# Products of the identity with itself, written into unread banks, in the gaps of TensorE at the starts and ends of four stages

## The chip, the cores and the metric

The kernel runs on one core of a Trainium2 chip, in one launch. The metric is the device time of an execution in microseconds. Three runs of the kernel before took 2521.31, 2522.30 and 2523.49 us; their median is 2522.3 us.

The engines have short names here: PE is TensorE, which multiplies matrices, DVE VectorE, ACT ScalarE, POOL GpSimd, and SP SyncE, which issues most transfers. PEld is the loading of PE's weights.

## The reference

Two layers on x of 4 x 1024 tokens of 256 channels, each with a sequence part and a mixture of experts, each on layer-normed x and added to it:

```python
def _L0_ffn_ref(x, gate_w, gate_b, w1, b1, w2, b2):
    logits = jnp.einsum('bsd,ed->bse', x, gate_w) + gate_b
    probs = jax.nn.softmax(logits, axis=-1)
    topk_vals, topk_idx = jax.lax.top_k(probs, K)
...
def _L1_ffn_ref(x, gate_w, w1, w2):
    cap = int(EXPERT_CAPACITY * T / E)
    scores = jnp.einsum('BTC,CE->BTE', x, gate_w)
    probs = jax.nn.softmax(scores, axis=-1)
    probs_et = jnp.transpose(probs, (0, 2, 1))
    top_p, top_idx = jax.lax.top_k(probs_et, cap)
    xin = jnp.take_along_axis(x[:, None, :, :], top_idx[..., None], axis=2)
    h = jax.nn.gelu(jnp.einsum('BElC,ECH->BElH', xin, w1), approximate=False)
...
x = x + _L0_attn_ref(_layernorm(x, axis=-1), ...)
x = x + _L0_ffn_ref(_layernorm(x, axis=-1), ...)
x = x + _L1_attn_ref(_layernorm(x, axis=-1), ...)
x = x + _L1_ffn_ref(_layernorm(x, axis=-1), ...)
```

`_L0_attn_ref` is a selective state-space scan, `_L0_ffn_ref` sends each token to its two best of eight experts, `_L1_attn_ref` is causal attention with low-rank projections, and in `_L1_ffn_ref` each of eight experts chooses its 256 best tokens of each batch.

## The kernel before

Every part is written as stages, and a stage is one block with an instruction list of its own for each engine. The lists of a block run side by side and wait on semaphores. At the end of a block all five engines meet at a barrier, and only then the next block begins. What an engine does inside a block comes in the order in which the code has it; no scheduler stands between. The 4096 tokens lie in 32 tiles of 128.

The stages in the order of time: the state-space layer; routing to two experts (`route_top2`, from 1016.96 us of the profiled span); its experts (`experts_top2`, PE busy from 1053.35 to 1326.69); normalisation and projection for attention (`norm_project`, from 1335.46); attention (from 1452.22); its output projection; choosing and the second experts (`choose_experts`, from 1976.94 to the end).

In `route_top2` DVE finds each token's two experts, PE multiplies their membership with a triangular and an all-ones matrix for the ranks (L1490, L1491), and a long chain of small DVE steps makes slots of them. Then, in five steps of tiles (8, 8, 8, 4, 4), DVE makes one-hot rows, ACT makes marks of them, and PE adds their products in one bank (L1497). DVE turns that bank into the list `ids` of rows to gather, its last instruction there (L1482). In `experts_top2` POOL gathers rows by that list (L1538), PE transposes them (L1564) and multiplies them with two weights (L1575, L1586).

In `norm_project` eight chunks of 512 tokens are normalised, transposed (`turn_rows`, L1807), projected down and up (`project_low`, L1816; `project_up`, L1824), turned by the rotary angles on DVE and POOL, transposed per head (`turn_heads`, L1834) and stored in three parts by ACT, DVE and SP.

In `choose_experts` a search of 15 digits runs between DVE and PE (L2809). Then come for the first expert the ranks (`ranks(0)`, L2816 and L2817), one-hots on DVE, and lists of rows in two pairs of batches (L2894). POOL gathers the rows and meanwhile the ranks of the other seven experts are made (`ranks(1)`). PE turns the rows (`turn`, L2840), multiplies them with the first weight (`up`, L2853), and after each quarter of it makes one batch of the next expert's list (`lists`, L2829), which waits for DVE's one-hots (L3057).

`ident` is the 128x128 identity in f32. `PS` is PE's accumulator of eight banks of 128x512.

## Time and profile before

| | us |
|---|---|
| median of the runs before | 2522.3 |
| the profiled execution's own time | 2521.95 |
| its span | 2520.2 |
| PE busy | 2234.5 |
| DVE busy | 1766.6 |
| ACT busy | 1330.9 |
| POOL busy | 1379.6 |

The span is the stretch that the trace covers, from the first instruction to the last. The mean granted clock of PE in it is 0.949 of the full one. A "busy" PE counts the modelled end of each product, so that it reads higher than the work in it. The chain of waits that ended last is nothing but PE in its larger part: 16% of the span by PE within the last stage, and 4% of "issue", time in which nothing that the profile shows was waited for.

### The profile page before, as it was taken

To read this page: it belongs to the slowest core of one execution; us is meant where nothing else is said; L and a number is where in the kernel's file an instruction comes from. 1 tells how busy PE (TensorE), PEld (TensorE's weight loads), DVE (VectorE), ACT (ScalarE), POOL (GpSimd) and SP (SyncE) were. 2 spreads that over 40 slices of the span, in tenths; PEclk is the share of its full clock that TensorE was granted. 3 is DMA by queue.
4 is the path that set the end of the run, shared out by engine and by line. 5 is a ranking of instruction groups with operands and counts; after the bars stand their busy time and mean duration, and the time that the engine had idled before them with its cause. 6 is when DMAs were issued, how large, how long until landed. Compare 5 with 4: busy or idle time off the path is not lost. (4 is left out here: it accounts for less than half of the span.)

```text
span 2520.2 us, 34686 instructions
## 1 busy us (share of the span) xinstructions
PE 2234.5 (89%) x11166; PEld 1307.6 (52%) x11167; DVE 1766.6 (70%) x2686; ACT 1330.9 (53%) x2549; POOL 1379.6 (55%) x1040
## 2 busy tenths in 40 slices
PE   8895988988988989499995689999998469999998
PEld 3342444544544545499993434433444336666666
DVE  6997999999999998655555789989895751111100
ACT  5777887787787786322223536666665211111110
POOL 1545999899899896277765413333333123334332
PEclk9997999999999999699997879999999779999999
DMA  5357346026026022644447624333322613333322
GB/s 167 144 195 246 107 140 201 17 84 200 18 84 201 17 67 74 206 71 72 71 62 161 133 53 79 74 77 70 76 55 57 201 37 72 71 68 74 72 50 26
DMA packets 160819, 248.95 MB, mean 99 GB/s; under 512 B 33233, under 2 KB 105745, under 8 KB 160530
## 3 DMA queue, kind: packets, MB, share of 16 engines
q1 hardware_dynamic: 131394, 208.02, 27.5%
q0 software_dynamic: 29280, 39.11, 9.6%
q8 instruction: 77, 1.26, 0.2%
q14 instruction: 68, 0.56, 0.1%
HBM read 161.08 MB, written 90.57 MB: 100 GB/s over the span
## 5 line engine op out<-in xcount | busy, mean ns | idle before, releaser
L1263 POOL TENSOR_TENSOR scan_hC<-scan_h,scan_c_all 128x1024 f32<-128x1024 f32 x256 | 612.4, 2415 | 65.1 <-DVE scan_h L1118 64.0
L1118 DVE TENSOR_TENSOR_SCAN scan_h<-scan_dA,banks 128x1024 f32<-128x1024 f32 x224 | 504.5, 2276 | 21.9 <-ACT scan_dA L1040 13.3
L893 PE MATMUL banks<-scan_hC,all_ident 128*128 128x512 f32 x1024 | 488.4, 601 | 26.4 <-DVE scan_xc L1125 26.4
L2394 ACT ACTIVATE attn_pt<-banks 128x1024 f32<-128x1024 f32 (+3 forms) x384 | 291.3, 812 | 169.8 <-PE banks L2342 167.9
L1033 ACT ACTIVATE scan_scaled<-mamba_duT,mamba_bT 128x128 f32<-128x128 f32 x1024 | 313.7, 390 | 20.4 <-PE banks L870 20.0
L2285 POOL TENSOR_SCALAR_AFFINE_SELECT attn_pt<-attn_pt 128x256 f32<-128x256 f32 x256 | 102.7, 407 | 330.7 <-ACT attn_pt L2394 328.0
L893 PEld LDWEIGHTS banks<-scan_hC,all_ident 128*128 128x128 f32 x1024 | 185.6, 192 | 180.2 <-issue 130.1
L3111 DVE TENSOR_TENSOR ffn_y<-banks,ffn_gates 128x512 f32<-128x512 f32 x32 | 22.1, 692 | 334.7 <-PE banks L2869 328.0
L3158 POOL DMA_INDIRECT out<-ffn_y,ffn_ids x64 | 105.3, 1645 | 270.4 <-DVE ffn_y L3111 260.7
L2416 DVE TENSOR_REDUCE attn_m_lo<-banks 128x1 f32<-128x512 f32 (+3 forms) x368 | 225.2, 655 | 28.5 <-PE banks L2307 22.0
L2307 PE MATMUL banks<-attn_K,attn_Q 96*128 96x512 bf16 (+3 forms) x768 | 233.0, 340 | 6.9 <-DVE attn_mask L2406 5.9
L2853 PE MATMUL banks<-ffn_xgT,ffn_w 128*128 128x512 f32 x512 | 229.1, 599 | 0.8 <-ACT ffn_xgT L2919 0.8
L2869 PE MATMUL banks<-ffn_w,ffn_hT 128*128 128x256 f32 x1024 | 228.6, 380 | 0.0
L2869 PEld LDWEIGHTS banks<-ffn_w,ffn_hT 128*128 128x128 f32 x1024 | 191.9, 190 | 28.5 <-issue 4.3
L2342 PE MATMUL banks<-attn_Q,attn_K 99*128 99x512 bf16 (+3 forms) x768 | 183.5, 327 | 1.4 <-ACT attn_pt L2394 1.2
L2926 ACT ACTIVATE ffn_hT<-banks 128x1024 f32<-128x1024 f32 x64 | 65.6, 1025 | 210.6 <-PE banks L2853 203.3
L870 PEld LDWEIGHTS banks<-all_ident,scan_scaled 128*128 128x128 f32 x1024 | 117.2, 143 | 103.5 <-DVE scan_h L1118 72.2
L2358 PE MATMUL banks<-attn_pt,attn_v_all 128*32 128x512 f32 (+3 forms) x1536 | 163.6, 498 | 0.8 <-POOL attn_pt L2285 0.6
L2307 PEld LDWEIGHTS banks<-attn_K,attn_Q 96*128 96x128 bf16 x768 | 73.1, 98 | 162.3 <-DVE attn_m_lo L2416 68.4
L1040 ACT ACTIVATE scan_dA<-mamba_dt,mamba_a_neg 128x1024 f32<-128x1024 f32 x112 | 127.6, 1147 | 54.3 <-DVE scan_h L1118 46.9
L870 PE MATMUL banks<-all_ident,scan_scaled 128*128 128x128 f32 x1024 | 139.7, 280 | 17.6 <-DVE scan_h L1118 16.2
L2853 PEld LDWEIGHTS banks<-ffn_xgT,ffn_w 128*128 128x128 f32 x512 | 96.1, 191 | 107.6 <-issue 106.9
(349 smaller groups left out, 3824.6 us busy)
## 6 DMA issues: line engine op xcount, KB each, us to landing
scan_c_all<-scratch_bc SPq DMA_DIRECT2D x64, 512.0 KB, 6.1
ffn_w<-in_e_w SPq DMA_DIRECT2D x16, 1024.0 KB, 5.4
attn_Q<-scratch_q SPq DMA_DIRECT2D x96, 128.0 KB, 4.1
scratch_x<-front_xc SPq DMA_DIRECT2D x8, 1024.0 KB, 5.6
scratch_z<-front_zs SPq DMA_DIRECT2D x8, 1024.0 KB, 7.3
scan_xc<-scratch_x SPq DMA_DIRECT2D x16, 512.0 KB, 3.8
scan_zs<-scratch_z SPq DMA_DIRECT2D x16, 512.0 KB, 4.7
scratch_o<-attn_ot SPq DMA_DIRECT2D x16, 512.0 KB
```

The costliest lines, as they stand in the source:

```text
L870: mm = pe.transpose(PS[:, (s % 2) * HALVES + half, i * P:(i + 1) * P], scaled[:, half * TPB // HALVES + i, :], ident[:, :])
L893: mm = pe.matmul(PS[:, YB + i, :], ident[:, :], hC[:, u % NHC, i * BANK:(i + 1) * BANK], start=s == 0, stop=s == NST - 1, skip_group_check ...
L1033: op = act.activation(scaled[:, t, :], duT[:, t, :], ACT.Copy, scale=bT[:, t, i:i + 1])
L1118: dve.tensor_tensor_scan(h[:, u % NH, :], decay, drive, 0.0, ALU.mult, ALU.add).then_inc(scanned, 1)
L1263: pool.tensor_tensor(hC[:, u % NHC, :], h[:, u % NH, :], c_all[:, s, :], ALU.mult).then_inc(hC_done, 1)
L2307: mm = pe.matmul(PS[:, k % NSB, at:at + width], Q[0:KR, kv, j0 + z, tile * P:(tile + 1) * P], K[0:KR, kv, k0:k0 + width], start=True, stop ...
L2342: mm = pe.matmul(PS[:, ST + 2 * pair + z, 0:BANK - lo], K[:, kv, kb * P:(kb + 1) * P], Q[:, kv, 2 * pair + z, h * BANK + lo:(h + 1) * BANK ...
L2358: mm = pe.matmul(PS[j * VW:(j + 1) * VW, OB, lo:BANK], v_all[:, b * KB + kb, kv, :], pt[:, (NSTEP * w + x) % 4, j, 0:BANK - lo], start=kb ...
L2394: act.activation(pt[:, at % 4, 2 * pair:2 * pair + 2, 0:width], PS[:, ST + 2 * pair:ST + 2 * pair + 2, 0:width], ACT.Exp, scale=HD ** -0.5 ...
L2416: dve.tensor_reduce(dst, PS[:, k % NSB, 0:nj * width].rearrange("p (j x) -> p j x", j=nj), AX, ALU.max).then_inc(piece_read, 1)
L2853: mm = pe.matmul(PS[:, HB + (hp % 2) * 2 + i, :], w1[:, s, k, (2 * hp + i) * P:(2 * hp + i + 1) * P], xgT[:, pr, k, :], start=k == 0, stop ...
L2869: mm = pe.matmul(PS[:, YB + z, hf * DM:(hf + 1) * DM], hT[:, pr, c, j * P:(j + 1) * P], w2[:, s, c, :], start=c == 0, stop=c == HC - 1, sk ...
```

## The change

A helper `keep_busy(pe, g, bank, count)` issues `count` products of `ident` with `ident` into a bank that nobody reads at that time; each overwrites the same 128 columns. They wait for nothing and signal nothing. It is called in PE's list of three stages:

- `route_top2`: 40 after the ranks, 4 ahead of the second to fifth step of marks, 26 behind the last, at the end of the block.
- `norm_project`: 48 ahead of the first transposes, 30 ahead of the last chunk's `turn_heads`, 26 behind it, at the end of the block.
- `choose_experts`: none within the search; 7 ahead of `ranks(0)`, 24 behind it, 7 ahead of the second pair of lists, 8 ahead of `ranks(1)`, 7 behind it, and 2 after each of the first two transposes.

Nothing else moves, and the other engines' lists are as they were.

```diff
--- before.py
+++ after.py
@@ -1359,7 +1359,7 @@
         block = ctx.enter_context(nc.Block())
         STEPS = [(0, 8), (8, 16), (16, 24), (24, 28), (28, NT)]
         TC = CH // P
-        WB, TB, IB = 3, 4, 2
+        WB, TB, IB, SPARE = 3, 4, 2, 7
 
         @block.sync
         def _(sp):
@@ -1489,7 +1489,10 @@
             m = member[:, :, :].rearrange("p t e -> p (t e)")
             pe.matmul(PS[:, WB, 0:NT * NE], before_b[:, :], m, start=True, stop=True)
             pe.matmul(PS[:, TB, 0:NT * NE], ones_b[:, :], m, start=True, stop=True).then_inc(ranks_psum, 1)
+            keep_busy(pe, g, SPARE, 40)
             for i, (first, last) in enumerate(STEPS):
+                if i:
+                    keep_busy(pe, g, SPARE, 4)
                 pe.wait_ge(lane_made, i + 1)
                 pe.wait_ge(marked, i + 1)
                 for t in range(first, last):
@@ -1498,6 +1501,7 @@
                                        marks[:, t, k, :, :].rearrange("p a b -> p (a b)"),
                                        start=(t, k) == (0, 0), stop=(t, k) == (NT - 1, TOPK - 1))
             mm.then_inc(found, 1)
+            keep_busy(pe, g, SPARE, 26)
 
 
 CENTRED = 4
@@ -1837,6 +1841,7 @@
                     mm.then_inc(t_psum, 1)
 
             pe.wait_ge(g["ident_in"], 16)
+            keep_busy(pe, g, LB, 48)
             turn_rows(0)
             loads.wait(pe)
             project_low(0)
@@ -1844,12 +1849,15 @@
             for q in range(NCH + 1):
                 if q < NCH:
                     project_up(q)
+                else:
+                    keep_busy(pe, g, XB, 30)
                 if q:
                     turn_heads(q - 1)
                 if q + 2 < NCH:
                     turn_rows(q + 2)
                 if q + 1 < NCH:
                     project_low(q + 1)
+            keep_busy(pe, g, XB, 26)
 
         @block.scalar
         def _(act):
@@ -2816,7 +2824,9 @@
                 pe.matmul(PS[:, EARLIER[q], 0:wide], before_b[:, :], both, start=True, stop=True)
                 pe.matmul(PS[:, WHOLE[q], 0:wide], ones_b[:, :], both, start=True, stop=True).then_inc(ranked, 1)
 
+            keep_busy(pe, g, YB, 7)
             ranks(0)
+            keep_busy(pe, g, LB, 24)
 
             def lists(e, b, first):
 
@@ -2889,15 +2899,20 @@
             pe.wait_ge(consts_in, 32)
             pe.wait_ge(vals_made, 2 * HALF)
             for b in range(BATCH):
+                if b == BH:
+                    keep_busy(pe, g, LB, 7)
                 pe.wait_ge(onehot_made, b + 1)
                 for i in range(TPB):
                     mm = pe.matmul(PS[:, YB + b // BH, b % BH * HALF * VALS:(b % BH + 1) * HALF * VALS], onehot[:, b % 2, i, :],
                                    vals[:, :, :, b * TPB + i, 0:1].rearrange("p h v e -> p (h v e)"),
                                    start=b % BH == 0 and i == 0, stop=i == TPB - 1, skip_group_check=True)
                 mm.then_inc(listed, 1)
+            keep_busy(pe, g, LB, 8)
             ranks(1)
+            keep_busy(pe, g, LB, 7)
             for k in range(KC):
                 turn(0, 0, k, True)
+                keep_busy(pe, g, LB, 2)
             pe.wait_ge(places_read, 2)
             for hp in range(UH):
                 up(0, 0, 0, hp, True)
@@ -3247,6 +3262,12 @@
         mamba_scan(nc, g, bc_parts, dram, for_scan, early, odd_rows, xn_rows, x_rows)
 
 
+def keep_busy(pe, g, bank, count):
+
+    for _ in range(count):
+        pe.matmul(g["PS"][:, bank, 0:P], g["ident"][:, :], g["ident"][:, :], start=True, stop=True)
+
+
 def top2_layer(nc, g, xn_rows, x_rows, odd_rows):
 
     with ExitStack() as whole:
```

In routing, PE's rows of the program, before (-) and now (+), at the end of the block; the rows L3268 are the added products, L1497 and L1500 the same line of marks:

```order
 L1491 MATMUL banks<-route_member,route_ones_b 128x256
-L1497 MATMUL banks<-route_marks,route_in_lane 128x144 x64
+L3268 MATMUL banks<-all_ident 128x128 x40
+L1500 MATMUL banks<-route_marks,route_in_lane 128x144 x16
+L3268 MATMUL banks<-all_ident 128x128 x4
...
+L1500 MATMUL banks<-route_marks,route_in_lane 128x144 x8
+L3268 MATMUL banks<-all_ident 128x128 x26
 L1326 UNCONDITIONAL_BRANCH
```

The 64 products of marks now stand in five pieces with four added ones between, and 26 stand between the last piece and the branch that ends the block.

POOL's rows of the changed program around the end of the same block, with the semaphores that its instructions wait for:

```order
L1394 MEMSET route_start 128x8
L1396 CAST route_before_b<-moe1r_before_p 128x128 [waits mamba_pick_made]
L1326 UNCONDITIONAL_BRANCH
L1539 UNCONDITIONAL_BRANCH [waits barrier_Pool_Activation_PE_DVE_SP_gather]
L1542 DMA ffn_xg<-scratch_xn_gates,moe_ids 128x264 x8
```

The eight gathers follow the barrier of all five engines, in whose count PE is one.

In the choosing stage, PE's rows behind the search, before:

```order
L2809 MATMUL banks<-choose_above,choose_ones_b 128x96 x120
L2816 MATMUL banks<-choose_member_b,choose_before_b 128x64
L2817 MATMUL banks<-choose_member_b,choose_ones_b 128x64
L2894 MATMUL banks<-moe_vals,ffn_onehot 128x10 x32
L2816 MATMUL banks<-choose_member_b,choose_before_b 128x448
L2817 MATMUL banks<-choose_member_b,choose_ones_b 128x448
L2840 MATMUL banks<-all_ident,ffn_xg 128x128 x8
L2853 MATMUL banks<-ffn_xgT,ffn_w 128x512 x4
```

And now:

```order
L2817 MATMUL banks<-choose_above,choose_ones_b 128x96 x120
L3268 MATMUL banks<-all_ident 128x128 x7
L2824 MATMUL banks<-choose_member_b,choose_before_b 128x64
L2825 MATMUL banks<-choose_member_b,choose_ones_b 128x64
L3268 MATMUL banks<-all_ident 128x128 x24
L2906 MATMUL banks<-moe_vals,ffn_onehot 128x10 x16
L3268 MATMUL banks<-all_ident 128x128 x7
L2906 MATMUL banks<-moe_vals,ffn_onehot 128x10 x16
L3268 MATMUL banks<-all_ident 128x128 x8
L2824 MATMUL banks<-choose_member_b,choose_before_b 128x448
```

Seven products now stand between the search's last product and the first rank, and 24 between the ranks and the first list.

## Rows read from the trace of the kernel before

**Rows 1.** the page: the granted clock in 40 equal slices, in tenths

```profile
PEclk9997999999999999699997879999999779999999
```

**Rows 2.** order of time, PE around routing: start, us, instruction [idle before <-releaser]

```profile
1036.39 2.08 PE L1497 MATMUL banks<-route_marks,route_in_lane 128*128 128x144 bf16 x16 [12.19 <-ACT route_marks L1385]
...
1053.35 0.66 PE L1564 MATMUL banks<-all_ident,ffn_xg 128*128 128x128 f32 x2 [5.73 <-DMA ffn_xg<-scratch_xn_gates,moe_ids]
...
1055.44 3.62 PE L1575 MATMUL banks<-ffn_xgT,ffn_w_own 128*128 128x128 f32 x16
...
1067.58 1.95 PE L1575 MATMUL banks<-ffn_xgT,ffn_w_own 128*128 128x128 f32 x16
...
1069.37 1.89 PE L1586 MATMUL banks<-moe_w,ffn_hidT 128*128 x8
```

**Rows 3.** the same view, all engines, where routing ends

```profile
1045.52 0.95 ACT L1385 ACTIVATE route_marks<-route_in_tile 128x144 bf16<-128x144 bf16 x4
...
1048.59 0.23 DVE L1482 SCALAR_TENSOR_TENSOR moe_ids<-route_id_f,route_empty 128x72 int32<-128x72 f32 x1
...
1050.10 1.19 POOL L1538 DMA_INDIRECT ffn_xg<-scratch_xn_gates,moe_ids  x1 [28.74 <-SPq L1509]
```

**Rows 4.** the same view, where the output projection ends

```profile
1976.01 0.66 PE L2558 MATMUL banks<-all_ident,oln_lt 128*128 128x128 f32 x4 [0.71 <-ACT oln_lt L2594]
...
1976.94 0.39 SPq L2785 DMA_DIRECT2D out<-all_X  x1
```

**Rows 5.** windows of a microsecond, PE: length, busy, granted clock, DMA share, GB/s

```profile
1050.00:1051.00 1.00, 0.00 (x0) 0.89 0.00 0
...
1061.00:1062.00 1.00, 1.00 (x10) 0.99 0.33 110
...
1443.00:1444.00 1.00, 0.05 (x1) 0.65 0.88 84
...
1446.00:1447.00 1.00, 0.78 (x4) 0.64 1.11 143
...
1450.00:1451.00 1.00, 0.00 (x0) 0.57 1.10 387
```

**Rows 6.** order of time, all engines, head of the attention projection

```profile
1335.46 1.28 ACT L1859 ACT_TABLE_LOAD   x1 [12.35 <-PEq L1509]
...
1346.05 1.94 PE L1807 MATMUL banks<-all_ident,proj_xn 128*128 128x128 f32 x8 [19.36 <-DVE proj_xn L2001]
...
1349.20 3.70 PE L1816 MATMUL banks<-proj_xnT,attn_w_low 128*96 128x512 f32 x4 [1.21 <-ACT proj_xnT L1863]
...
1351.22 2.17 POOL L2038 TENSOR_SCALAR proj_xn<-all_X,proj_rstd,proj_nmr 128x256 f32<-128x256 f32 x4
...
1354.42 1.53 PE L1824 MATMUL banks<-attn_w_up,proj_low 96*128 96x384 f32 x4
```

**Rows 7.** the same view, end of the projection and start of attention

```profile
1443.95 2.82 PE L1834 MATMUL banks<-all_ident,proj_rq 128*128 128x128 f32 x12 [6.03 <-DVE proj_rq L1991]
...
1450.89 0.67 SPq L1785 DMA_DIRECT2D scratch_k<-proj_parts  x1
...
1452.22 1.28 ACT L2394 ACT_TABLE_LOAD   x1 [3.25 <-PEq L1721]
...
1453.83 2.37 DVE L2416 TENSOR_REDUCE attn_m_lo<-banks 128x4 f32<-128x512 f32 x4 [1.22 <-PE banks L2310]
```

**Rows 8.** the same view, the choosing stage behind the search

```profile
2024.26 0.23 PE L2816 MATMUL banks<-choose_member_b,choose_before_b 128*128 128x64 bf16 x1 [1.80 <-DVE choose_member_b L3015]
...
2037.66 0.55 PE L2816 MATMUL banks<-choose_member_b,choose_before_b 128*128 128x448 bf16 x1 [2.28 <-DVE choose_member_b L3015]
...
2044.19 5.30 PE L2853 MATMUL banks<-ffn_xgT,ffn_w 128*128 128x512 f32 x8 [0.78 <-ACT ffn_xgT L2919]
...
2047.80 3.49 DVE L3057 TENSOR_TENSOR ffn_onehot<-ffn_lanes,moe_lane 128x1024 bf16<-128x1024 f32 x3
...
2049.32 0.36 PE L2829 MATMUL banks<-moe_vals,ffn_onehot 128*128 128x10 bf16 x8
```

## Prediction

> **What bounds the kernel now.** I read the page's clock line first: the granted clock of TensorE over 40 slices falls below nine tenths around the starts of stages [rows 1]. Then I took the order of time on PE at each place the change touches, to see how long PE is idle there and who releases it. The program is a string of stages, and in each one another engine leads: around routing, PE waits 12.19 us and 5.73 us for ScalarE and for gathered rows [rows 2]; at the head of the projection 19.36 us for VectorE [rows 6]; in the choosing stage for VectorE again [rows 8]. A faster PE clock is worth something only where PE itself is last, so each place is costed by the wait that ends last there.
>
> **Price of one added multiply.** It is a 128x128 f32 product that is no transpose, the same shape as L1575. The trace counts two matmuls for each such call: 8 calls a tile in the code, x16 in the rows. At the low clock x16 take 3.62 us, 0.226 us each; at the full clock the next group begins 1069.37 - 1067.58 = 1.79 us later, 0.112 us each [rows 2]. So one filler costs 0.224 us at the full clock and 0.452 us at the low one. These are the two bounds.
>
> **When the clock moves.** The granted clock of a microsecond's row, between 0.50 (1.2 GHz) and 1.00 (2.4 GHz), tells at what point in it the level changed. At the start of the experts PE stopped at 1053.35 - 5.73 = 1047.62 and the clock fell at 1050.78, 3.2 us later; at the end of the projection it fell at 1450.14, 3.4 us after work that ended at 1443.95 + 2.82 = 1446.77. The longest hold is 5.4 us: PE stopped at 1443.95 - 6.03 = 1437.92, and the clock fell at 1443.3. After dense work begins it rose in 2.8 us at the least (from 1443.95 to 1446.72) and in 5.6 us, nearly 6 with the transposes just ahead, at the most (1055.44 to 1061.0) [rows 2, 5, 7]. I take 4 us for a rise, near the middle, and 3.2 us for a fall, from the row of the place in question; the ends make the range.
>
> **The change, part by part.** 82 fillers go into routing, 104 into the projection, 57 into choosing.
>
> Routing, the first 40: they start when the ranks are done, at 1036.39 - 12.19 = 1024.2, and the marks are due at 1036.39 [rows 2]. With a rise after 4 us, 9 run cold and 31 warm: 4.0 + 31 x 0.224 = 10.9 us, to 1035.1. With the slowest rise, 6.0 + 27 x 0.224 = 12.0, to 1036.2. No delay. The four times 4 lie in gaps of a stage that ScalarE leads; 0.9 us each when warm. The last marks are ready at 1045.52 + 0.95 = 1046.47 [rows 3] and PE ends 1.15 us behind them now, some 0.6 us warm. VectorE's list of ids waits for PE there, but it has other work of its own almost until then, so I book nothing for that half microsecond; a gain of 0.5 is the bound.
>
> Routing, the last 26: these stand behind the last product and ahead of the end of the stage. The order of instructions shows POOL's first branch of the next stage waiting on the barrier of all five engines, so PE's arrival counts. PE would be through with the marks at about 1047.1 and with 26 x 0.224 = 5.8 us of fillers at 1052.9. Before, the last arrival was VectorE with the list of ids, at 1048.59 + 0.23 = 1048.82, and POOL's first gather followed at 1050.10 [rows 3]. That this barrier waits for PE's multiplies to be finished, and not only issued, is best seen at the end of the output projection: PE's last product there ends at 1976.01 + 0.66 = 1976.67 and the next stage begins at 1976.94 [rows 4]. With 0.2 for the last product's own latency the gather is issued 1052.9 + 0.2 - 1048.82 = **4.3 us later**. It takes 1053.35 - 1050.10 = 3.25 us from there to the first transpose [rows 2, 3], so this comes at about 1057.6, 4.5 us after the last filler. That is longer than 3.2 us, so the clock has fallen again, and the experts start cold, as before. Before, the rise took 6 us there; with 4 us it costs half of the difference less, about -0.9. Routing: **+3.4 us**, from +1.0 (the clock holds over 4.5 us, so about 3 us of the 6 cold ones are given back, and a little) to +10 (below).
>
> The Trainium skill (TensorE: Matmul & The Clock Gate, Why this matters for your kernels) warns against idle gaps between bursts, since the clock then returns to its low level. By that rule the last 26 give the experts nothing, as in the sum above; the fall after 3.2 us agrees, the hold of 5.4 us does not.
>
> Projection, 48 at the head: the stage's engines begin at 1335.46, and the first transpose is due at 1346.05 [rows 6]. With a rise after 4 us: 4.0 + 39 x 0.224 = 12.7, to 1348.2, so the transposes start 2.2 us late. But they take half of 1.94, ScalarE's copy 1.1 us with its waits, and the low product half of 3.70. That ends near 1352.3, where it ended at 1352.9. Then come the second chunk's transposes, and these wait for POOL's normalised rows, 1351.22 + 2.17 = 1353.39. The up product thus starts at about 1353.9 in place of 1354.42 [rows 6]: **-0.5**, from -0.6 to +0.5 with the slowest rise and a later start.
>
> Projection, 30 and 26 at the end: PE is free at 1437.9. 30 x 0.224 = 6.7 us end at about 1444.6, and the last transposes were due at 1443.95 [rows 7]. They start 0.6 late, run in 1.4 instead of 2.82 and end near 1446.0 rather than 1446.77. What follows them moves by about -0.8, so SP's last store, which ended the stage at 1450.89 + 0.67 = 1451.56, ends near 1450.8. PE, though, has 26 x 0.224 = 5.8 us behind the transposes and arrives at about 1451.8: PE is now the last at this barrier too, **+0.2**. The attention then starts warm. Its first reduction waits 1.22 us for PE, of which cold products are most, and after that VectorE runs on its own pace [rows 7]: **-0.4**, from 0 to -2.
>
> Choosing: the search's last product is done at 2024.26 - 1.80 = 2022.46. Its last issue is a little earlier; I take 2022.3. The clock is low through the search, so the 7 fillers cost 7 x 0.43 to 0.452 = 3.0 to 3.2 us, to about 2025.3, and the ranks were due at 2024.26 [rows 8]: **+1.0** on VectorE's chain, which waits for them. The 24 behind them need 5.4 us warm and 7.0 with four microseconds' rise counted from 2022.3. They end near 2031.3, when the second batch's marks come (now a microsecond later), so they cost nothing. Later ones lie in gaps. What VectorE gets back is the cold products in its chain: the wide rank products of 0.55 us, of which half is the bound, and a little of the short list products: together **-0.6**, from 0 [rows 8]. The up product, 5.30 us now, will take 3.4. But its successor waits for VectorE's one-hot, made from 2047.80 on, and PE was through just as it came (2049.32) [rows 8]. So PE waits there and its gain is lost. From there on PE leads to the end, and the stage's shift is VectorE's: **+0.4**.
>
> Sum: 3.4 - 0.5 + 0.2 - 0.4 + 0.4 = +3.1 us. The profiled execution took 2521.95 us, of which the span is 2520.2; it is 0.35 under the median of the runs, 2522.3. So 2525.05 in its terms and **2525.4 us** as a median.
>
> **Rivals.** First, the last 26 don't hold the barrier: PE's queue runs ahead and PE arrives while they still run. The gather then starts within 0.6 us of before, the fillers cover the wait for it, and the experts start warm: 6 us cold become 3. Routing gives -3, the rest -0.3 without the +0.2, and the time is about 2519. Against it stands the stage start 0.27 us after the end of PE's last product [rows 4]; for it, that only four short products were queued there.
>
 No row shows the queue.
>
> Second, slower: the clock falls in the gaps among the rounds of marks, in spite of the four times 4. A round of 16 products and 4 fillers then needs 2.08 + 1.8 = 3.9 us [rows 2], more than ScalarE takes to make the marks, the last marks are done some 3.9 us late, and the 26 start cold: 4.0 + 17 x 0.224 = 7.8. Together 3.9 + 2.0 + 4.3 = +10 in routing instead of +4.3, and 2531 in all. It decides if the clock is low when the second round begins. For it speaks that the marks ran at the low clock through all their rounds before; against it, that the 40 leave the clock high and no gap is then longer than 2 us.
>
> Third, the rise takes 6 us everywhere, so that the fillers do little of what they are for: routing 4.3 without the -0.9, head +0.5, end of the projection +0.2, attention 0, choosing +1.0: +6.0, 2528.3 as a median.
>
> **How the numbers follow.** A step of 0.2%, 5 us, is what a measurement of this kernel can tell from no change: 2517.3 to 2527.3. The likeliest case has 0.55 and spreads from 2523 to 2528, the first rival 0.16, the second 0.19, the third 0.10. Faster needs the first rival and a warm start of the attention worth 2 us more: 0.07. Slower is the second rival, most of the third and a tenth of the forecast's: 0.33. Same: 0.60. The range, 2518.5 to 2532, reaches to the first rival and takes in the second.
>
> **What would show it.** Right: POOL's first gather of the experts near 1054.4 and idle before it released by PE; PE idle for over 4 us before the first transposes, which run at the low clock; the projection's barrier ended by PE; the ranks of the choosing stage a microsecond late behind 7 slow fillers. Wrong: the gather still near 1050 while fillers run, or L1575's first x16 at 1.8 us.

## The result and the profile after

The changed kernel takes 2528.89 us as a median of 13 runs, the kernel before 2523.38 in the same comparison: a ratio of 1.0021 with a 95% interval of 1.0014 to 1.0029, or 5.3 us, between 3.5 and 7.3. That is slower, and right at the 0.2% that the prediction calls measurable. The forecast was 2525.4, that is 3.1 more than before. The profiled execution took 2530.98 us, its span 2528.9; so this trace is 2.1 us over the median.

PE's row of the page and the granted clock in the 40 slices, after:

```profile
PE 2287.6 (90%) x11652; PEld 1363.8 (54%) x11653; DVE 1770.2 (70%) x2686; ACT 1327.0 (52%) x2549; POOL 1377.3 (54%) x1040
PEclk9997999999999999899998889999999689999999
```

PE has 486 more products (two for each added one) and 53 us more of busy time, and against [rows 1] the clock is higher in four slices and lower in one. The span is 8.7 us longer all the same. Where that arises is read in the order of time. The first round of marks, routing's end and the experts' start, after (columns: start, duration, engine, line, operation, tiles, in brackets the idle time before and its releaser):

```profile
1036.17 1.16 PE L1500 MATMUL banks<-route_marks,route_in_lane 128*128 128x144 bf16 x16 [0.74 <-ACT route_marks L1385]
...
1046.42 0.66 PE L1500 MATMUL banks<-route_marks,route_in_lane 128*128 128x144 bf16 x8
1046.92 6.02 PE L3268 MATMUL banks<-all_ident 128*128 128x128 f32 x52
1048.30 0.23 DVE L1482 SCALAR_TENSOR_TENSOR moe_ids<-route_id_f,route_empty 128x72 int32<-128x72 f32 x1
1053.98 1.19 POOL L1542 DMA_INDIRECT ffn_xg<-scratch_xn_gates,moe_ids  x1 [32.94 <-SPq L1513]
1057.16 0.66 PE L1568 MATMUL banks<-all_ident,ffn_xg 128*128 128x128 f32 x2 [4.21 <-DMA ffn_xg<-scratch_xn_gates,moe_ids]
1058.94 3.62 PE L1579 MATMUL banks<-ffn_xgT,ffn_w_own 128*128 128x128 f32 x16
```

The list of ids is done at 1048.53, as early as in [rows 3]; but the gather starts at 1053.98, 1.04 us behind the end of the 52 added rows, where it started at 1050.10. PE is then idle for 4.21 us, and the first 16 products take 3.62 us as in [rows 2]. Single microseconds around it (the stretch and its length, busy time of PE, PEld, DVE, ACT and POOL, then the granted clock, the DMA's share and GB/s):

```profile
1055.00:1056.00 1.00, 0.00 (x0) 0.00 (x0) 0.69 (x1) 0.00 (x0) 0.69 (x2) 1.00 0.16 38
1056.00:1057.00 1.00, 0.00 (x0) 0.00 (x0) 0.00 (x0) 0.00 (x0) 0.69 (x2) 0.72 0.28 97
1057.00:1058.00 1.00, 0.66 (x2) 0.29 (x2) 0.00 (x0) 0.08 (x1) 0.81 (x1) 0.50 0.50 135
1063.00:1064.00 1.00, 1.00 (x9) 1.00 (x9) 0.72 (x3) 0.38 (x1) 0.85 (x1) 0.87 0.39 106
```

The clock (1.00 for 2.4 GHz, 0.50 for 1.2) falls at 1056.44, 3.5 us after the last added product and 0.7 before it is wanted. The head and the end of the projection, after, and the attention's first reduction:

```profile
1338.18 13.33 PE L3268 MATMUL banks<-all_ident 128*128 128x128 f32 x96 [8.59 <-PEq L1513]
1339.12 2.31 SPq L1769 DMA_DIRECT2D all_X<-scratch_x_rows  x1
1351.35 1.04 PE L1811 MATMUL banks<-all_ident,proj_xn 128*128 128x128 f32 x8
1353.69 1.32 POOL L2037 DMA_DIRECT2D all_X<-scratch_odd_rows  x1 [2.35 <-DMA all_X<-scratch_x_rows]
1355.10 2.17 POOL L2046 TENSOR_SCALAR proj_xn<-all_X,proj_rstd,proj_nmr 128x256 f32<-128x256 f32 x4
1357.88 1.46 PE L1828 MATMUL banks<-attn_w_up,proj_low 96*128 96x384 f32 x4
...
1448.98 5.97 PE L3268 MATMUL banks<-all_ident 128*128 128x128 f32 x52
1453.89 1.20 SPq L1789 DMA_DIRECT2D scratch_k<-proj_parts  x1
1455.75 1.28 ACT L2402 ACT_TABLE_LOAD   x1 [4.12 <-PEq L1725]
1456.97 1.29 DVE L2424 TENSOR_REDUCE attn_m_lo<-banks 128x4 f32<-128x512 f32 x2 [0.83 <-PE banks L2318]
```

The stage starts 2.68 us late (1338.14 against 1335.46 in [rows 6]), the up product 3.46 late, the attention 3.53 late (1455.75 against 1452.22 in [rows 7]). POOL's normalised rows start 16.96 us into the stage, where it was 1351.22 - 1335.46 = 15.76. At the end PE's 26 (to 1454.95) and SP's last store (to 1455.09) end together; the attention starts 0.66 us behind the store, as it did before (1452.22 against 1451.56 in [rows 7]). The choosing stage, after:

```profile
2028.66 3.32 PE L3268 MATMUL banks<-all_ident 128*128 128x128 f32 x14
2031.77 0.26 PE L2824 MATMUL banks<-choose_member_b,choose_before_b 128*128 128x64 bf16 x1
2050.76 3.67 PE L2863 MATMUL banks<-ffn_xgT,ffn_w 128*128 128x512 f32 x8 [0.33 <-ACT ffn_xgT L2934]
2056.22 0.38 PE L2839 MATMUL banks<-moe_vals,ffn_onehot 128*128 128x10 bf16 x8 [1.79 <-DVE ffn_onehot L3072]
2056.45 5.38 PE L2863 MATMUL banks<-ffn_xgT,ffn_w 128*128 128x512 f32 x8
```

The 7 are cold and hold the ranks up; the first up product takes 3.67 in place of 5.30 [rows 8], then PE waits 1.79 us for the one-hot, and the second up product takes 5.38. Between these stages lies the output projection, whose code is the same in both kernels. Its first 76 products, after:

```profile
1933.06 18.33 PE L2533 MATMUL banks<-attn_w_out,attn_o_dense 128*128 128x256 f32 x76 [1.25 <-PEq L2215]
1953.99 3.67 PE L2533 MATMUL banks<-attn_w_out,attn_o_dense 128*128 128x256 f32 x8 [2.60 <-DVE all_X L2628]
```

In the trace of before the 76 take 16.64 and the wait is 0.45. The clock is low twice there after, and not before. Windows of PE (stretch, length, busy time and products, granted clock, the DMA's share and GB/s), first of before, then of after:

```profile
1930.00:1934.00 4.00, 4.00 (x19) 1.00 0.40 119
1951.00:1955.00 4.00, 3.92 (x24) 1.00 0.00 0
...
1933.00:1937.00 4.00, 3.94 (x11) 0.58 0.38 110
1954.00:1958.00 4.00, 4.00 (x13) 0.57 0.00 0
```

So of the 8.7 us some 3.3 arise in code that no edit touches. That asked for experiments: each part alone, and second traces of both kernels.

### The profile page after: what moved, and what is told of

Read it like the earlier page. It is cut to its first block and busy times, and to the rows that moved or that the text cites. A ratio compares the mean times of both kernels' runs of the same rounds, so it can differ in the third digit from the quotient of the medians.

```text
span 2528.9 us, 35657 instructions
## 1 busy us (share of the span) xinstructions
PE 2287.6 (90%) x11652; PEld 1363.8 (54%) x11653; DVE 1770.2 (70%) x2686; ACT 1327.0 (52%) x2549; POOL 1377.3 (54%) x1040
## 3 DMA queue, kind: packets, MB, share of 16 engines
q8 instruction: 80, 1.31, 0.2%
```

## The experiments

The theories are that the barrier at the end of a block is held until PE's added products are finished (mine), or PE's queue runs ahead of it (the first rival), and that the rest of the loss belongs to the added products of the projection and of choosing, or to chance. Stages are compared by their own length, since the start of routing alone lies between 1014.95 and 1020.54 us in the traces.

**Routing's tail taken out.**

```diff
-            keep_busy(pe, g, SPARE, 26)
```

> The changed kernel without the 26 multiplies behind the last marks of routing; all other added multiplies stay. Theory (the barrier at the end of the stage is held until PE's multiplies are finished): VectorE's list of ids is the last arrival again, POOL's first gather of the experts comes some 1.7 us behind it, near 1049.9 us in place of 1053.98; PE is idle for about 6 us, the experts start at the low clock and give back the 0.9 us that the later start had saved, so the experts run about 3 us earlier than in the changed kernel and the median falls from 2528.9 to about 2526. Rival (the late gather has another cause than these 26): the gather stays near 1054 and the median near 2528.9.

Measured: 2526.6 us, 1.0012 of before (1.0003 to 1.0021). The gather is back at its old place, 33.15 us after the start of routing (before 33.14, after 37.23):

```profile
1049.27 1.19 POOL L1541 DMA_INDIRECT ffn_xg<-scratch_xn_gates,moe_ids  x1 [28.68 <-SPq L1512]
```

**The tail doubled.**

```diff
-            keep_busy(pe, g, SPARE, 26)
+            keep_busy(pe, g, SPARE, 52)
```

> The changed kernel with 52 multiplies in place of 26 behind the last marks of routing. Theory (barrier held until they are finished): the first gather comes 26 x 0.224 = 5.8 us later than in the changed kernel, near 1059.8; PE is then idle over 4 us again and the experts start at the low clock as before, so the median rises by 5.8 to about 2534.7. Rival (PE's queue runs ahead; PE arrives when the last of them is issued, not done): with the queue holding a few dozen of them the gather moves by less than half of that, and the experts start at the full clock, since the multiplies then end within 3 us of the first transposes; median within 2528 to 2531.

Measured: 2533.04 us, 1.0040 (1.0026 to 1.0053). PE's added products and the gather:

```profile
1047.38 11.82 PE L3268 MATMUL banks<-all_ident 128*128 128x128 f32 x104
1060.25 1.19 POOL L1542 DMA_INDIRECT ffn_xg<-scratch_xn_gates,moe_ids  x1 [38.74 <-SPq L1513]
```

The gather comes 43.04 us after the start of routing, 5.81 later than with 26: 26 x 0.224 = 5.82. It again starts 1.05 us behind the end of the last one. By the queue of 64 instructions that the prediction cites from the Trainium skill (TensorE: Matmul & The Clock Gate, the queue depths under the array's architecture) it could have started with dozens of these open; here it does not start while any is. The median rose by 4.2 us, where 5.8 were expected; medians are good to some 2 us, the rows to far less.

**The tail moved behind the barrier.**

```diff
-            keep_busy(pe, g, SPARE, 26)
+            keep_busy(pe, g, SPARE, 8)
...
         def _(pe):
+            keep_busy(pe, g, 7, 17)
             loads.wait(pe)
```

> The changed kernel with 8 of the 26 left ahead of the barrier at the end of routing and 17 put behind it, first thing of PE in the experts' stage, ahead of its wait for the weights. Theory: the 8 end with VectorE's list of ids, so the first gather is back near 1050; PE runs the 17 from about 1049.3 to 1053.1, while the gather is on its way, the clock stays high, the first 16 products take 1.95 us and not 3.62, and the experts run in step some 3 us earlier than in the kernel before, 6 earlier than in the changed kernel: median about 2522 to 2523. Rival (the head of the experts is bound by the gathers, not by PE's clock): the second gather's rows come 1.6 us behind the first's whatever the clock, and the gain over the run without the 26 is 1 us or less: median about 2525.

Measured: 2522.58 us, 0.9996 (0.9987 to 1.0005), 6.3 under the changed kernel's median and 4.0 under the run without the tail. PE's 17 begin before POOL's gather, and the experts start at the full clock:

```profile
1047.43 4.03 PE L3269 MATMUL banks<-all_ident 128*128 128x128 f32 x34 [0.30 <-PEq L1326]
1048.17 1.19 POOL L1542 DMA_INDIRECT ffn_xg<-scratch_xn_gates,moe_ids  x1 [28.87 <-SPq L1513]
1051.49 0.41 PE L1569 MATMUL banks<-all_ident,ffn_xg 128*128 128x128 f32 x2
...
1053.22 1.95 PE L1580 MATMUL banks<-ffn_xgT,ffn_w_own 128*128 128x128 f32 x16
```

From the first to the third transposes it is 3.52 us, where the two traces of before have 5.51 and 4.99: a gain of 1.5 to 2.0, not the 3 that was expected, since the second tile's rows come 1.46 us behind the first's. The rival had a point. Against the run without the tail (4.30) it is 0.8 in the trace, so the 4.0 of the medians, each good to some 2 us, is more than the head of the experts accounts for.

**Choosing's products taken out**, these two calls and the four behind them.

```diff
-            keep_busy(pe, g, YB, 7)
             ranks(0)
-            keep_busy(pe, g, LB, 24)
```

> The changed kernel without the 57 multiplies of the choosing stage; those of routing and projection stay. Theory: the first ranks come 1.1 us earlier behind the search, the first lists products of the second expert 0.5 us earlier, and the second up product takes 3.7 us again in place of 5.4, since the clock rises late, during the first up product, and does not fall in the wait behind it: the stage is 2.2 us shorter and the median falls from 2528.9 to about 2526.7. Rival (the fall of the clock at the second up product has nothing to do with the added multiplies and comes from where the stage happens to lie): the second up product stays near 5.4 us and only about 0.5 us come back. In all four runs the output projection, whose code is that of the kernel before, took 46.97 us there and 50.27 in the changed kernel, with the clock low in two spells; if that comes from the shift of its start alone, it goes to one value or the other from run to run and not with the multiplies that are taken out.

Measured: 2529.86 us, 1.0023 (1.0013 to 1.0033). Missed: nothing is gained. The ranks are back (41.62 us after the search's first product), and the second up product takes 3.68; but the first takes 5.88, and from the ranks to the third up product it is 30.03 us, hardly less than the 30.58 of the changed kernel's trace. So the 2.2 us that I read off one trace were not the part's price.

**The head of the projection.** From the run with the moved tail, the 48 are taken out:

```diff
             pe.wait_ge(g["ident_in"], 16)
-            keep_busy(pe, g, LB, 48)
             turn_rows(0)
```

> The run with 8 and 17 at the end of routing, and in addition without the 48 multiplies at the head of the projection; the 30 and 26 at its end and the choosing stage's stay. Measured so far, from the start of the projection to the attention's first reduction: 118.37 us in the kernel before, 117.88 to 121.49 with the three groups of the projection, 120.62 in the run with 8 and 17. Theory (the early rise brings the clock up before PE has steady work, PE then waits up to 2.1 us for POOL's normalised rows, the clock falls there and the up products take 4.4 to 5.3 us for eight in place of 2.9): without the 48 the clock is low at the first transposes and rises by itself during the low product and the up products as in the kernel before; the stretch is 118.0 and the median 2.0 to 2.5 lower, near 2520.3. Rival (the long up products come from the later rows of the residual, not from the 48): the stretch stays near 120 and the median near 2522.5.

Measured: 2520.8 us, 0.9988 (0.9979 to 0.9997), 1.8 less, though its interval and that of the run with the moved tail (0.9987 to 1.0005) overlap. The projection to the attention's first reduction takes 116.75 us (with the 48: 120.62). The theory of the falling clock shows in the run without the tail, where PE waits for POOL, and the clock, raised early, is low in the next products (4.44 us for eight; in the changed kernel four take 1.46). In the run with the moved tail, which this one is to be compared with, PE waits 2.03 us there and eight take 5.28. The rows of the run without the tail:

```profile
1351.05 0.63 PE L1810 MATMUL banks<-all_ident,proj_xn 128*128 128x128 f32 x4 [2.11 <-POOL proj_xn L2045]
1352.12 0.63 PE L1810 MATMUL banks<-all_ident,proj_xn 128*128 128x128 f32 x4 [0.45 <-POOL proj_xn L2045]
1352.58 4.44 PE L1827 MATMUL banks<-attn_w_up,proj_low 96*128 96x384 f32 x8
```

Without the 48 POOL's rows come earlier too (16.34 us into the stage against 17.27), so this run alone does not part the falling clock from the late rows.

**Choosing rearranged**, from the run without the 48:

```diff
-            keep_busy(pe, g, YB, 7)
             ranks(0)
-            keep_busy(pe, g, LB, 24)
+            keep_busy(pe, g, LB, 16)
...
                 up(0, 0, 0, hp, True)
+                if hp == 0:
+                    keep_busy(pe, g, LB, 4)
                 lists(1, hp, True)
```

> As the run without the 48, and the choosing stage changed: without the 7 ahead of the first ranks, 16 in place of 24 behind them, and 4 new ones between the first up product and the next expert's lists. Theory: the first ranks come 41.64 us after the first round of the search as in the kernel before (42.75 in the changed kernel), ranks to third up product stays near 28.8 (29.48 before) since the 4 shorten the idle stretch of PE ahead of the lists to under a microsecond and the clock holds; the stage is 0.6 us shorter than in the kernel before, and the median about 2519.3, 4 us below the kernel before. Rival (what the choosing stage loses or gains is chance of where the clock falls, and the multiplies do nothing for it): ranks to third up product between 29.5 and 30.6, median 2520.5 or more.

Measured: 2520.03 us, 0.9986 (0.9977 to 0.9995): the lowest median of all, and below both kernels; from the run without the 48 it can't be told (2520.8, with nearly the same interval). The ranks come at 41.61, ranks to third up product 28.83. The first two up products, with the four between:

```profile
2041.05 3.67 PE L2862 MATMUL banks<-ffn_xgT,ffn_w 128*128 128x512 f32 x8 [0.33 <-ACT ffn_xgT L2935]
2044.55 1.05 PE L3269 MATMUL banks<-all_ident 128*128 128x128 f32 x8
2046.43 0.37 PE L2838 MATMUL banks<-moe_vals,ffn_onehot 128*128 128x10 bf16 x8 [0.82 <-DVE ffn_onehot L3073]
2046.65 3.68 PE L2862 MATMUL banks<-ffn_xgT,ffn_w 128*128 128x512 f32 x8
```

Whether the four do anything is not shown: in five traces without them the clock also held over a wait of 1.71 to 1.75 us.

**The parts alone, and both kernels again.** The kernel before with one part's calls added and nothing else:

> The kernel before with nothing added but the projection's three groups, 48, 30 and 26. Theory as recorded ahead of the change (-0.5 at the head, +0.2 at the end, -0.4 in the attention): 0.7 us faster, median 2522.7. Theory after the first runs (head: the clock comes up before PE has steady work and falls again while PE waits for POOL): the stretch from the start of the projection to the attention's first reduction is 119 to 121 in place of 118.4, median 2524 to 2526.

> The kernel before with nothing added but the choosing stage's 57 multiplies. As recorded: first ranks 1.0 to 1.1 later than the 41.62 us after the first round of the search, ranks to third up product 0.6 to 1.0 shorter than 29.48 to 29.92, together +0.4: median 2523.0 to 2523.2. Rival (the clock, raised early, falls in the 1.7 us that PE waits for VectorE's one-hot, as in the first trace of the changed kernel): ranks to third up product 30.6, median 2525.

> The kernel before with nothing added but routing's 40, four times 4, and 26 multiplies. As recorded: first gather 4.1 to 4.3 later than 33.2 us after the start of the stage, the experts' head 0.3 to 0.9 shorter, together +3.4: median 2522.7 + 3.4 = 2526.1. If the three parts of the change add up, this one and the projection's alone (+1.3) and the choosing stage's alone make the 5.5 of the whole. Rival (what the 26 cost is given back by the experts' warm start): median within 1 us of 2522.7.

> The kernel before once more, unchanged, for a second trace of it. In the first trace the first 76 products of the output projection took 16.64 us with the clock held at 1.00 and the stretch from there to the first round of the search 52.65 us; in five traces of kernels with multiplies added elsewhere it took 53.98 to 55.96, the 76 either 16.64 or 18.33. If the fall of the clock in the short waits there is chance, this run may show either; a second 52.65 with the clock held would speak for the added multiplies, through the shift of what lies behind them, as its cause. The time is that of the kernel before, 2523.4.

> The changed kernel once more, unchanged, for a second trace of it. In its first trace two things stood out that no step of the prediction had: the second up product of the choosing stage took 5.38 us (ranks to third up product 30.58, against 28.75 to 28.89 in four other traces with the same added multiplies there), and the output projection, whose code is untouched, took 55.96 us to the first round of the search. If both are chance, this trace shows about 28.8 for the one and anything between 52.6 and 56 for the other; if they belong to the changed kernel, both come again. Time 2528.9.

Measured, in us (stretches of the trace; medians and ratios of the runs):

| | before, 2 traces | after, 2 traces | routing alone | projection alone | choosing alone |
|---|---|---|---|---|---|
| start of routing to first gather | 33.14, 33.35 | 37.23, 37.24 | 37.22 | 33.30 | 33.28 |
| projection to attention's first reduction | 118.37, 117.95 | 118.83, 121.67 | 118.29 | 117.99 | 117.41 |
| output projection to the search's first product | 52.65, 54.77 | 55.96, 55.87 | 55.18 | 52.58 | 54.52 |
| from there to the first ranks | 41.64, 41.62 | 42.75, 42.72 | 41.61 | 41.61 | 42.42 |
| ranks to third up product | 29.48, 29.92 | 30.58, 28.85 | 29.92 | 29.53 | 28.77 |
| the traced execution's own time | 2521.95, 2523.19 | 2530.98, 2532.81 | 2530.16 | 2518.99 | 2521.73 |
| median | 2522.57 (second) | 2528.89, 2529.64 | 2527.69 | 2524.02 | 2523.39 |
| ratio to before | | 1.0021, 1.0024 | 1.0014 | 1.0004 | 1.0000 |
| its interval | | 1.0014 to 1.0029, 1.0015 to 1.0033 | 1.0005 to 1.0023 | 0.9995 to 1.0013 | 0.9991 to 1.0009 |

The parts add up, 1.0018 to 1.0021 or 1.0024, within their intervals. Routing carries most: 0.0014 x 2523 = +3.5 us. Of the projection alone a stretch of 119 to 121 was expected; 117.99 misses it, but that trace is of the fastest of its eleven runs, 5.0 us under their median. The second trace of after settles the second up product: 3.68 there, so the 5.38 is not the kernel's own; the low clock came there in one trace of seven. The output projection of unchanged code reads 52.65 and 54.77 in two traces of before. In the second the 76 are again at the full clock, and the loss lies behind a wait for POOL, after which the products are low:

```profile
1928.68 16.64 PE L2525 MATMUL banks<-attn_w_out,attn_o_dense 128*128 128x256 f32 x76 [1.25 <-PEq L2207]
1945.77 2.16 PE L2525 MATMUL banks<-attn_w_out,attn_o_dense 128*128 128x256 f32 x8 [0.44 <-DVE all_X L2620]
1950.36 1.09 PE L2539 MATMUL banks<-all_ident,moe2r_xn_all 128*128 128x128 f32 x4 [2.43 <-POOL moe2r_xn_all L2681]
```

The second trace of after also shows what ends the projection. PE's 26 end at 1457.84, SP's last store at 1458.67, and the attention starts 0.66 us behind the store:

```profile
1451.87 5.97 PE L3268 MATMUL banks<-all_ident 128*128 128x128 f32 x52
1457.41 1.26 SPq L1789 DMA_DIRECT2D scratch_k<-proj_parts  x1
1459.33 1.28 ACT L2402 ACT_TABLE_LOAD   x1 [4.90 <-PEq L1725]
```

**The head once more.** Twelve wide products in place of the 48, in the best run:

```diff
+            four = g["ident"][:, None, :].to_broadcast([P, 4, P])
+            for _ in range(12):
+                pe.matmul(PS[:, LB, :].rearrange("p (a b) -> p a b", a=4), g["ident"][:, :], four, start=True, stop=True)
             turn_rows(0)
```

> The run with the choosing stage changed, and at the head of the projection 12 multiplies of the identity by four copies of it side by side (128x512), where the changed kernel has 48 of 128x128: the same columns and the same time on PE, a quarter of the instructions. In seven traces with the 48, POOL's second DMA issue of the head starts 15.55 to 16.18 us after the start of the stage, its normalised rows 16.96 to 17.60, the first up product 19.74 to 20.37, and one instruction packet travels in the first 12 us; in six without, these are 14.35 to 14.95, 15.76 to 16.36, 18.96 to 19.14, and the packet comes at 20 us or later. Theory A (the 192 added instructions bring PE's next load of instructions into the burst of loads at the head and delay the rows): with 48 instructions in place of 192 the packet leaves the first 12 us, POOL's issue is back near 14.9, the rows near 16.3, the up product at 19.1 to 19.4, though the first transposes start at 12.3 to 13.3 as with the 48; median about that of the run without the 48 or 0.5 us under it, near 2519.8. Theory B (the late transposes delay everything behind them, through ScalarE's copy, which stands ahead of the root for the next rows): the up product stays at 19.7 to 20.4, and the median is 2521 to 2523.

Measured: 2522.12 us, 0.9998 (0.9989 to 1.0007). The up product comes at 19.68, the rows at 16.90, POOL's issue at 15.49: all about as with the 48. (The traced execution took 2527.11 us, 5.0 over the median.) The first transfers by queue in the twelve microseconds around the start, in this run:

```profile
q1 hardware_dynamic: 4171, 2.91, 81.1%
q8 instruction: 1, 0.02, 1.0%
```

and in the run without the 48:

```profile
q1 hardware_dynamic: 4878, 2.94, 88.0%
```

The packet of instructions did not leave the head with 48 instructions in place of 192, so theory A was not put to its test, and neither number of it was met. Theory B gave the right time, but not by its way: ScalarE's root for the next rows waits 1.11 us for VectorE here, not behind the copy of late transposes, and the rows follow POOL's issue by 1.41 us, as everywhere.

## Why the prediction was right, and where it was wrong

The time lies in the range of 2518.5 to 2532, just above the 2523 to 2528 in which the likeliest case was to spread. The largest term held; of the smaller ones two rest on a step that failed, and one stage had no term.

- **Barrier: right.** The step "the gather is issued 4.3 us later" measured 3.9 to 4.1 us (37.23 and 37.24 against 33.14 and 33.35), and the doubled tail shows the cause. The first rival falls with it. (In its sum the rest without the +0.2 is -0.5, not -0.3, which leaves its 2519 as it is.)
- **The experts start cold: right.** The idle stretch was 4.21 us, the clock fell 0.7 us ahead of the first transposes. The term -0.9 fits the first pair of traces (the shift shrinks from 3.81 at the first transposes to 2.91 two tiles later), but two traces of before differ by 0.5 there themselves. All of routing, forecast at +3.4, measured +3.5 alone (1.3 to 5.8).
- **Rounds of marks: right.** Each group of 16 takes 1.16 us where it took 2.08, each of 8 takes 0.66, the clock holds, and the second rival falls.
- **Head of the projection: wrong.** Forecast -0.5. In seven traces with the 48 the up product starts 19.74 to 20.37 us into the stage, in six without 18.96 to 19.14: +0.6 to +1.4. The failed step is "these wait for POOL's normalised rows, 1351.22 + 2.17 = 1353.39": it took POOL's rows as given. With the 48 they start at 16.96 to 17.60, without at 15.76 to 16.36, since POOL's second DMA issue, ahead of them in its list, waits for rows that land later (15.55 to 16.18 against 14.35 to 14.95). The up product follows the rows by 2.77 or 2.78 us in 13 of the 14 traces, with the 48 and without; only in the first trace of before was it 3.20. So even the gain that the step counted on was there by chance, in the one trace that it was read from. Also the transposes were 2.6 late in the first trace and not 2.2, since the clock took 5.0 us to rise and not 4. Behind that, the clock raised early fell again in two of the seven, those with the longest waits of PE for these rows (2.03 and 2.11 us; in the other five 0.82 to 1.52); without the 48 PE came there with a wait of at most 0.14. From the start of the stage to the attention's first reduction the seven traces take 117.88 to 121.67 (mean 119.7), four with none of the projection's groups 117.41 to 118.37 (mean 118.0). So the stage, forecast at -0.7 with both ends, gave about +1.7 in traces and +1.0 by the runs (-1.3 to +3.3).
- **End of the projection: the size right, the step wrong.** The step "PE is now the last at this barrier too, +0.2" failed in both traces of after: the attention starts 0.66 us behind the end of SP's last store, as in both of before (0.65 and 0.66), while PE's 26 had ended 0.80 and 1.49 us ahead of it. PE was last in three other traces, by little (it ended 0.26 to 0.27 us ahead, the store 0.72 to 0.86). The attention's first reduction waits 0.83 in place of 1.22, the -0.4 forecast. Without the 48, the 30 and 26 give 116.75 and 116.88, 1.2 under the mean of 118.0, more than the 0.2 forecast for them.
- **Choosing: right.** The ranks are 0.7 to 1.1 us late (1.0 forecast). From them to the third up product it is 28.75 to 28.89 in six traces, against 29.48 to 30.03 in five without these calls: -0.6 to -1.3, where -0.6 was forecast. The run alone shows no difference (1.0000, or -2.3 to +2.3 us), which does not part +0.4 from nothing. The 1.7 us of the second up product were in one trace of seven with these calls.
- **No term at all for the output projection**, where after has 55.96 and 55.87 and before 52.65 and 54.77. It is unchanged code. The length goes with how often the clock is low in it: in its first 48 us it is never low in the two shortest of the 14 traces (52.58 and 52.65), once in seven of 53.98 to 55.18, and twice in three of 55.87 to 55.96. In the other two, of 55.87 and 57.88, it is low once and PE also waits for VectorE amid the 76. What makes the clock fall in one trace and hold in the next behind the same wait is not shown.

The third rival's value, 2528.3, lies nearest to the median. Its premise was a rise of 6 us everywhere. The rises measured 5.3 us in routing, 5.0 in the head, 4.0 in choosing (the granted clock of the microseconds from 1029, 1343 and 2032 is 0.94, 0.92 and 0.68); so it had the size of the head right, though not its cause, and the rest wrong: its nearness is luck. The forecast of 2525.4 was low by 3.5 us. Of these, 1.1 is the kernel before, 2523.38 in this comparison and 2522.3 in the three runs that the forecast started from. Of the other 2.4 the projection makes 1.7 by the runs (+1.0 against -0.7), within an interval of some 2 us either way; how much the output projection adds to the median stays open.

## What to carry to other kernels

Added work that waits for nothing still ends: put behind the last real product of a block it holds the barrier from when the other engines are done until it is done itself (4 of 5.8 us at the end of routing, nothing at the end of the projection, where SP was done later still). The same kind of products first thing behind the barrier cost nothing here and kept the clock. Fill only a gap whose end is set by another engine, and leave off before that engine is done. A clock raised early can fall again in the waits that follow, as it did here in some traces; that filling those too would help was not shown. Judge an edit of a few microseconds by stretches of several traces: one trace charged 2.2 us to a part that gave nothing back when it was taken out.

## What the runs showed of the hardware

In each of the eight traces with products at the head of the projection one packet of 0.02 MB of instructions (q8) travels in the first 12 us, in each of the six without it comes at 20 us or later. Where it falls into the first two microseconds (five traces), SP's third or fourth issue takes 1.91 to 2.56 us in place of 0.5 (2.31 in the row of after above), and the rows behind it land late. The Trainium skill (Runtime: NRT & Kernel Launch, Instruction fetch mechanics) has instructions fetched in blocks of 16 KiB by DMA and calls the cost mostly hidden. The size agrees (1.31 MB in 80 packets on the page of after, 77 before); the slow issues speak against the hiding in this stretch. That the packet delays the rows is argued from these traces, and so is that the added products draw it there; no run moved it while the products stayed.

The output projection of the same code took from 52.58 to 57.88 us in 14 traces. Behind the same wait of 1.25 to 1.26 us its first 76 products ran at the full clock in some and at the low one for a while in others (16.64 or 18.33 us). The 18.33 came in four of the eight traces with products at the head of the projection, two of the eight had 16.64, and in two a wait of 0.57 or 1.09 us for VectorE parted the 76, at the full clock; all six without had 16.64. What ties the two together, if anything does, stays open.
